# First edge loop of a four-layer graph network: inverse deviations by ACT's root and a Newton step on DVE, radial layers four steps apart

## The chip, the cores and the metric

One core of one Trainium2 chip runs the whole program. The metric is the device time in microseconds of one execution, lower is better. The engines named below are PE (matrix products and transposes), ACT (activations and copies), DVE (element-wise work), POOL (element-wise work, and here above all the engine that issues indirect gathers) and SP (issues plain transfers). Each engine runs its instructions in order, and they wait for one another through semaphores.

## The reference

Four message-passing layers run over a graph of 6,250 nodes and 100,000 edges, each followed by a residual sum and a norm. The change lies in the first one. For each edge its message is the sum of a row of the source node's table and a row of the target node's; the weights of the message's parts come out of a small radial network of the edge's 64 features, with a layer norm behind each of its two hidden layers:

```python
def _ln(x, g, b):
    xc = x - x.mean(-1, keepdims=True)
    return xc * jax.lax.rsqrt(jnp.square(xc).mean(-1, keepdims=True) + EPS) * g + b
...
ms = src_s[edge_src] + dst_s[edge_dst]
mv = src_v[edge_src] + dst_v[edge_dst]
h = jax.nn.silu(_ln(edge_scalars @ rw1 + rb1, rg1, rbe1))
h = jax.nn.silu(_ln(h @ rw2 + rb2, rg2, rbe2))
w = h @ rw3 + roff
```

The `rsqrt` in `_ln` is what the change computes in another way. From `w`, `ms`, `mv` and the edge's direction five products are built, put through a linear map, and give the attention logits and the values of the edge.

## The kernel before

The edges are cut into 196 macros (`NM`) of 512 edges: 4 tiles (`TM`) of 128 edges on the partitions. `layer0_edges` runs one software-pipelined loop over them. In step n each engine works on a different macro: the first hidden layer of macro n, its second one `LAG` = 3 steps later, the weights `w` of macro n - 6 (`WEIGHTS`), the products of macro n - 7, and so on to macro n - 11 (`LAST`). `steps` writes out the first steps, a hardware loop of four steps a turn, and the last ones; `i_of(skew)` tells which macro a part handles in a step, or none. So a number of fill steps at the start do radial work without gathers. Each engine's order is that in which its `body` is written.

What the parts do in a step, by the lines of the profile:

- SP loads the features `es` (L837) and the gather indices `ix` (L728), clears accumulators (L554) and stores values (L849). Before loading indices it waits until the gathers that used the buffer have landed.
- POOL issues eight gathers (L738, four of source rows into `gs`, four of target rows into `gd`; two buffers each), and then computes the inverse deviations (L867): `var` to the power -0.5 on 128 x 8 numbers, since the two hidden layers in flight (four tiles each) are normed together.
- PE turns and maps four tiles (L677, L687 to L689); between the second and the third it computes both hidden layers into `psH` (L928 from `es`; L932 and L936 from `h1`, for which it waits on ACT's Silus); then it turns the normed `hn` (L958) and multiplies `h2` into the weights `psW` (L966).
- ACT applies the two Silus to the turned `hn` (L879, L881), a tanh (L886), and copies PE's results out (L707, L713); between the second and third tile it squares `psH` into `sq` (L893) and copies it to `raw` (L895).
- DVE sums the squares to `var` (L987), multiplies `raw` by the inverse deviations into `hn` (L993, waits for POOL's power), scales the next `var` (L998), adds the gathered rows to `msg` (L1003), forms the products (L1042 to L1055), the cross products (L602 to L612) and the logits (L1008, L1017, L1026, L1031).

The mean is subtracted by the weights already, so only the variance is left to compute. The `var` that POOL reads in a step is DVE's of the same step:

```python
pool.wait_ge(sem("var"), 2 * j + 2)
wait(pool, sem("hn"), j - 1)
nc.gpsimd.tensor_tensor(rstd[u][:, :], var[u][:, :], W["half"][:, 0:2 * TM], ALU.pow).then_inc(sem("rstd"), 1)
```

Of the kernel before, what the change touches and what calls it, by code (L numbers as in the profile page):

```python
# [17 lines left out]
ALU = mybir.AluOpType  # L18
ACT = mybir.ActivationFunctionType
AX = mybir.AxisListType  # L20
# [548 lines left out]
def load_directions(nc, S, D, norm):  # L569

    vec, dirs = S.sb("vec", [P, ET, 3]), S.sb("dirs", [P, ET, 5])
    loaded, scaled = S.sem("vec_loaded"), S.sem("dirs")

    def sp_part(sp):
        sp.dma_start(vec[:, :, :], D["edge_attr_3"].rearrange("p (t c) -> p t c", c=3)).then_inc(loaded, 16)

    def dve_part(dve):
        dve.wait_ge(loaded, 16)
        nc.vector.tensor_tensor(dirs[:, :, 0:3], vec[:, :, :], bcast(norm[:, :], 2, 3), ALU.mult).then_inc(scaled, 1)
        nc.vector.tensor_tensor(dirs[:, :, 3:5], vec[:, :, 0:2], bcast(norm[:, :], 2, 2), ALU.mult).then_inc(scaled, 1)  # L580
        dve.wait_ge(scaled, 2)

    return dirs, sp_part, dve_part
# [213 lines left out]
def layer0_edges(nc, W, D, logits):  # L797


    LAG = 3  # L800
    WEIGHTS, PRODUCT, TURN, CROSS, LAST = *range(2 * LAG, 2 * LAG + 3), 2 * LAG + 4, 2 * LAG + 5
    RING = 4
    with ExitStack() as ctx:
        S = Names(nc, ctx, "e0")
        sem = S.sem
        dirs, sp_dirs, dve_dirs = load_directions(nc, S, D, W["norm"][0])
# [5 lines left out]
        raw, sq = pair("raw", [P, 2 * TM, 64]), pair("sq", [P, 2 * TM, 64])  # L812
        var, rstd = pair("var", [P, 2 * TM]), pair("rstd", [P, 2 * TM])
# [43 lines left out]
        def _(pool):  # L857
            def body(i_of_ring):
# [4 lines left out]
                if c := i_of(1, LAG):  # L863
                    j, u, _ = c
                    pool.wait_ge(sem("var"), 2 * j + 2)
                    wait(pool, sem("hn"), j - 1)
                    nc.gpsimd.tensor_tensor(rstd[u][:, :], var[u][:, :], W["half"][:, 0:2 * TM], ALU.pow).then_inc(sem("rstd"), 1)  # L867
# [4 lines left out]
        def _(act):  # L872
            def body(i_of_ring):
                i_of = by_two(i_of_ring)
                if c := i_of(LAG, LAG):
# [12 lines left out]
                def hidden():  # L888
                    if c := i_of(0, LAG):
# [3 lines left out]
                        nc.scalar.activation(sq[u][:, :, :], psH[:, :, :], ACT.Square)  # L893
                        wait(act, sem("hn"), j - 1)
# [78 lines left out]
        def _(dve):  # L973
# [7 lines left out]
            def body(i_of_ring):  # L981
                i_of = by_two(i_of_ring)
                if c := i_of(1, LAG):
                    j, u, _ = c
                    dve.wait_ge(sem("raw"), j + 1)
                    wait(dve, sem("rstd"), j - 1)
                    nc.vector.tensor_reduce(var[u][:, :], sq[u][:, :, :], AX.X, ALU.add).then_inc(sem("var"), 1)  # L987
                if c := i_of(LAG - 1, LAG):
                    j, u, _ = c
                    dve.wait_ge(sem("rstd"), j + 1)  # L990
                    wait(dve, sem("turned_h"), j - 1)
                    for n in range(2):
                        last = tt(hn[u][:, :, 1 - n, :], raw[u][:, TM * n:TM * n + TM, :], bcast(rstd[u][:, TM * n:TM * n + TM], 2, 64), ALU.mult)  # L993
                    last.then_inc(sem("hn"), 1)
                if c := i_of(1, LAG):
                    j, u, _ = c
                    dve.wait_ge(sem("var"), 2 * j + 1)
                    nc.vector.tensor_scalar(var[u][:, :], var[u][:, :], 1.0 / 64, 1e-5, ALU.mult, ALU.add).then_inc(sem("var"), 1)  # L998
                if m := i_of(PRODUCT):
# [3 lines left out]
                    tt(msg[:, :, :], gs[u][:, :, :], gd[u][:, :, :], ALU.add).then_inc(sem("msg"), 1)  # L1003
                if m := i_of(LAST):
# [4 lines left out]
                                                   op1=ALU.mult).then_inc(sem("leaky_a"), 1)  # L1009
                if m := i_of(PRODUCT):  # L1010
                    i, u, j = m
                    dve_products(nc, dve, i, psW, msg, msg, prod, dot, F[u], dirs_of(dirs, i, 0, 3), S,
                                 (sem("msg"), i + 1), (sem("lin_turned"), (i - 1) * TM))
                if m := i_of(LAST):
# [1818 lines left out]
```

## Time and profile before

| | us |
|---|---|
| time, median of 3 executions (lowest, highest) | 11961.54 (11959.34, 11985.71) |
| profiled execution: its own time | 11989.91 |
| profiled execution: span, first to last instruction | 11988.1 |
| busy in the span: PE | 9525.0 (79%) |
| busy in the span: DVE | 8523.0 (71%) |
| busy in the span: POOL | 8073.9 (67%) |
| busy in the span: ACT | 4590.6 (38%) |
| first edge loop: first and last power on POOL start at | 340.1 and 2775.8 |

The shares are averages over some ten stages with different limits. The changed loop takes about a fifth of the span; what it is worth is read from that stretch alone. The profile names an instruction by engine, line, operation and tiles (without buffer numbers), and puts the idle time ahead of an instruction down to whoever ended it; "issue" means that nothing the profile shows was waited for. A matrix instruction's end is modelled, so a busy PE may still run at a lower granted clock.

### The profile page before, as it was taken

How to read it: one execution, taken by the hardware profiler on the slowest of the kernel's cores; microseconds unless marked ns; L12 is line 12 of the kernel's file. 1: busy time of each engine (PE TensorE's matmuls, PEld its weight loads, DVE VectorE, ACT ScalarE, POOL GpSimd, SP SyncE). 2: the span in 40 equal slices, each digit the busy share in tenths (PEclk: the TensorE clock that was granted, in tenths of full speed). 3: DMA queues.
4: the chain of work that ended last, by engine and by line, in shares of the span. 5: the costliest groups of instructions: out<-in, count | busy, mean ns of one | idle time of the engine just before them, and what ended most of it. 6: DMA issues, size and time to landing. Idle time of an engine off the chain costs nothing. (4 is left out here: it accounts for less than half of the span.)

```text
span 11988.1 us, 244701 instructions
## 1 busy us (share of the span) xinstructions
PE 9525.0 (79%) x55109; PEld 8240.6 (69%) x55109; DVE 8523.0 (71%) x21245; ACT 4590.6 (38%) x11584; POOL 8073.9 (67%) x8212
## 2 busy tenths in 40 slices
PE   2899899983565599999999648888888465899995
PEld 1788888882554588888888547777777354666664
DVE  4577777778773355555555559999999876688873
ACT  1455455552002233333333236666666200344431
POOL 4788888873662378888888437777777364577760
PEclk7777777776896578788788669999999797799995
DMA  3455555553660155555555433333333374233331
GB/s 94 87 99 100 99 99 100 99 99 106 174 184 18 27 83 86 86 86 86 86 86 86 89 85 92 92 92 92 92 92 92 90 183 116 73 104 103 104 96 42
DMA packets 1350645, 1137.94 MB, mean 95 GB/s; under 512 B 558798, under 2 KB 1147330, under 8 KB 1349894
## 3 DMA queue, kind: packets, MB, share of 16 engines
q0 software_dynamic: 347904, 478.51, 21.3%
q1 hardware_dynamic: 854716, 646.96, 21.1%
q10 hardware_dynamic: 147914, 11.21, 0.9%
q8 instruction: 43, 0.70, 0.0%
q14 instruction: 68, 0.56, 0.0%
HBM read 767.61 MB, written 368.33 MB: 95 GB/s over the span
## 5 line engine op out<-in xcount | busy, mean ns | idle before, releaser
L738 POOL DMA_INDIRECT e_gd<-tab_dst,e_ix x1568 | 1728.6, 1102 | 477.7 <-issue 477.4
L738 POOL DMA_INDIRECT e_gs<-tab_src,e_ix x1568 | 1642.0, 1047 | 517.1 <-issue 452.8
L677 PE MATMUL e_psF<-w_ident,e_F 128*128 128x128 f32 x6272 | 1253.9, 308 | 245.3 <-ACT e_F L1980 229.6
L789 POOL DMA_INDIRECT acc<-e_sums,e_row x784 | 1259.4, 1606 | 261.5 <-issue 171.8
L707 ACT ACTIVATE e_FT<-e_psF 128x384 f32<-128x384 f32 (+1 forms) x2352 | 1073.7, 456 | 582.2 <-PE e_psF L677 563.0
L1546 PE MATMUL s_psS<-s_wv,s_hot 128*128 128x168 f32 (+1 forms) x3904 | 720.1, 333 | 594.8 <-POOL s_wv L1504 567.7
L1624 PEld LDWEIGHTS e_psS<-e_same,e_rows 128*128 128x128 f32 x6272 | 966.5, 239 | 302.0 <-issue 295.6
L1624 PE MATMUL e_psS<-e_same,e_rows 128*128 128x128 f32 x6272 | 1078.1, 334 | 94.0 <-DVE e_same L763 92.5
L1798 POOL DMA_INDIRECT e_g<-tab_src,e_er x976 | 936.4, 959 | 279.4 <-issue 229.5
L677 PEld LDWEIGHTS e_psF<-w_ident,e_F 128*128 128x128 f32 x6272 | 865.3, 165 | 376.8 <-issue 339.9
L1546 PEld LDWEIGHTS s_psS<-s_wv,s_hot 128*128 128x128 f32 x3904 | 611.5, 205 | 703.0 <-issue 489.3
L738 POOL DMA_INDIRECT e_g<-tab_src,e_ix x784 | 815.2, 1040 | 249.2 <-issue 198.1
L713 ACT ACTIVATE e_O<-e_psO 128x352 f32<-128x352 f32 (+1 forms) x1568 | 692.9, 442 | 380.6 <-PE e_psO L689 203.7
L1710 DVE TENSOR_TENSOR e_prod<-e_g,e_dirs 128x384 f32<-128x384 f32 x196 | 109.4, 558 | 1005.1 <-DMA e_g<-tab_src,e_ix 1005.1
L1679 ACT ACTIVATE e_turned<-e_psS 128x512 f32<-128x512 f32 x784 | 468.1, 597 | 703.8 <-PE e_psS L1624 693.5
L2291 POOL TENSOR_TENSOR n_st<-n_st,w_half 128x8 f32<-128x8 f32 x70 | 113.4, 1637 | 884.0 <-DVE n_st L2715 735.4
L1634 PE MATMUL e_psP<-w_l_out_v,e_turned 128*128 128x32 f32 x4704 | 703.3, 290 | 0.0
L1836 PE MATMUL e_psS<-e_rows,e_hot 128*128 128x384 f32 x1952 | 696.7, 500 | 0.8 <-DVE e_total L1903 0.8
L1634 PEld LDWEIGHTS e_psP<-w_l_out_v,e_turned 128*128 128x128 f32 x4704 | 688.7, 220 | 0.0
L1468 POOL TENSOR_TENSOR s_wv<-s_val,s_pb 128x128 f32<-128x128 f32 x976 | 614.1, 648 | 0.0
L2400 ACT ACTIVATE n_sT<-n_psA 64x512 f32<-64x512 f32 x70 | 41.4, 592 | 1470.0 <-PE n_psA L2305 1444.7
L1684 ACT ACTIVATE e_sums<-e_psP 128x192 f32<-128x192 f32 x784 | 259.6, 331 | 837.1 <-PE e_psP L1634 793.5
(492 smaller groups left out, 26119.8 us busy)
## 6 DMA issues: line engine op xcount, KB each, us to landing
s_val<-val SPq DMA_DIRECT2D x488, 320.0 KB
val<-e_O SPq DMA_DIRECT2D x392, 320.0 KB
e_krow<-in_src_t SPq DMA_DIRECT2D x196, 256.0 KB
sums<-e_total SPq DMA_DIRECT2D x244, 192.0 KB, 2.0
e_es<-in_es SPq DMA_DIRECT2D x196, 130.0 KB
e_gs<-tab_src,e_ix POOLq DMA_INDIRECT x1568
e_gd<-tab_dst,e_ix POOLq DMA_INDIRECT x1568
e_es<-in_es SPq DMA_DIRECT2D x196, 128.0 KB
```

What stands on the lines that cost most here:

```text
L677: last = nc.tensor.transpose(psF[:, P * g:P * g + P], F[:, k, P * g:P * g + P], ident[:, :])
L707: nc.scalar.activation(FT[:, k, :], psF[:, 0:width], ACT.Copy).then_inc(S.sem(tag + "_FT"), 1)
L713: nc.scalar.activation(O[:, k, :], o[:, 0:width], ACT.Copy).then_inc(S.sem(tag + "_O"), 1)
L738: pool.indirect_dma_start(into[t][u][:, k, :], None, tables[t], bass.IndirectOffsetOnAxis(ix[u][:, t, k:k + 1], 0))\
L789: pool.indirect_dma_start(acc[k], bass.IndirectOffsetOnAxis(T["row"][u][:, k:k + 1], 0), T["sums"][u][:, k, :], None, compute_op=ALU.add). ...
L1468: return tt(heads(wv), heads(val), bcast(pb[u][:, :, :], 3, n // H), ALU.mult)
L1546: last = nc.tensor.matmul(psS[u][:, 0:width], hot[u][:, k, :], wv[u][:, k, :], start=(k == 0), stop=(k == TM - 1))
L1624: last = nc.tensor.matmul(psS[:, k % 2, P * c:P * c + P], rows[u][:, k, P * c:P * c + P], T["same"][u][:, k, :], start=True, stop=True, sk ...
L1634: last = nc.tensor.matmul(o[:, 96 + C1 * d:96 + C1 * d + C1], f[:, P * d + P:P * d + 2 * P], W["l1_out_v"][:, :], start=True, stop=True, s ...
L1679: nc.scalar.activation(turned[k % 2][:, :], psS[:, k % 2, :], ACT.Copy).then_inc(sem("moved"), 1)
L1798: pool.indirect_dma_start(g[u % ROWS4][:, k, :], None, D["tab_src"], bass.IndirectOffsetOnAxis(er[u][:, k, 12:13].bitcast(I32), 0))\
L1836: last = nc.tensor.matmul(psS[u % 2][:, 0:width], hot[u % 2][:, k, :], rows[u % 2][:, k, :], start=(k == 0), stop=(k == TM - 1))
```

## The change

In the first edge loop the power on POOL is gone. In its place ACT takes the square root of two macros' variances at a time (128 x 16), in every second step and at the top of the step; DVE takes the reciprocal and improves it by one Newton step, r (1.5 - 0.5 var r r), in four small instructions spread among its others. Scaling `raw` into `hn` moves behind the message products. `LAG` goes from 3 to 4, so every later stage comes later too, and `LAST` is 13 instead of 11; `raw` gets four buffers, and `var` and `rstd` hold two macros each. The vectors of the directions are loaded into the memory of the logits, which are not written yet.

```diff
@@ -566,9 +566,9 @@
 F2_X, F2_W = 96, 256
 
 
-def load_directions(nc, S, D, norm):
-
-    vec, dirs = S.sb("vec", [P, ET, 3]), S.sb("dirs", [P, ET, 5])
+def load_directions(nc, S, D, norm, vec=None):
+
+    vec, dirs = S.sb("vec", [P, ET, 3]) if vec is None else vec, S.sb("dirs", [P, ET, 5])
     loaded, scaled = S.sem("vec_loaded"), S.sem("dirs")
 
     def sp_part(sp):
@@ -797,20 +797,22 @@
 def layer0_edges(nc, W, D, logits):
 
 
-    LAG = 3
+    LAG = 4
+    ROOT, SCALE = 2, LAG - 1
     WEIGHTS, PRODUCT, TURN, CROSS, LAST = *range(2 * LAG, 2 * LAG + 3), 2 * LAG + 4, 2 * LAG + 5
     RING = 4
     with ExitStack() as ctx:
         S = Names(nc, ctx, "e0")
         sem = S.sem
-        dirs, sp_dirs, dve_dirs = load_directions(nc, S, D, W["norm"][0])
+        vec = logits[:, :, :].rearrange("p t h -> p (t h)")[:, 0:3 * ET].rearrange("p (t c) -> p t c", c=3)
+        dirs, sp_dirs, dve_dirs = load_directions(nc, S, D, W["norm"][0], vec)
         pair = lambda name, shape: [S.sb(f"{name}{u}", shape) for u in range(2)]
         es = pair("es", [65, ME])
         ix = [S.sb(f"ix{u}", [P, 2, TM], I32) for u in range(2)]
         gs, gd = pair("gs", [P, TM, CX]), pair("gd", [P, TM, CX])
 
-        raw, sq = pair("raw", [P, 2 * TM, 64]), pair("sq", [P, 2 * TM, 64])
-        var, rstd = pair("var", [P, 2 * TM]), pair("rstd", [P, 2 * TM])
+        raw, sq = [S.sb(f"raw{u}", [P, 2 * TM, 64]) for u in range(RING)], pair("sq", [P, 2 * TM, 64])
+        var, root, rstd, part = (pair(name, [P, 2, 2 * TM]) for name in ("var", "root", "rstd", "part"))
         hn = pair("hn", [P, TM, 2, 64])
         h1, h2 = pair("h1", [P, ME]), pair("h2", [65, ME])
         one = S.sb("one", [1, P])
@@ -860,11 +862,6 @@
                 if m := i_of(WEIGHTS):
 
                     pool_gather(nc, pool, *m, ix, (D["tab_src"], D["tab_dst"]), (gs, gd), S, (sem("msg"), m[0] - 1))
-                if c := i_of(1, LAG):
-                    j, u, _ = c
-                    pool.wait_ge(sem("var"), 2 * j + 2)
-                    wait(pool, sem("hn"), j - 1)
-                    nc.gpsimd.tensor_tensor(rstd[u][:, :], var[u][:, :], W["half"][:, 0:2 * TM], ALU.pow).then_inc(sem("rstd"), 1)
 
             steps(pool, NM, LAST, body, RING)
 
@@ -872,6 +869,12 @@
         def _(act):
             def body(i_of_ring):
                 i_of = by_two(i_of_ring)
+                if (c := i_of_ring(ROOT, LAG)) and c[1] % 2 == 1:
+                    j, u, quad = c
+                    n, two = u // 2, 2 * quad + u // 2
+                    act.wait_ge(sem("var"), 2 * j + 2)
+                    wait(act, sem("recip"), two - 1)
+                    nc.scalar.activation(root[n][:, :, :], var[n][:, :, :], ACT.Sqrt).then_inc(sem("root"), 1)
                 if c := i_of(LAG, LAG):
                     j, u, _ = c
                     act.wait_ge(sem("turned_h"), j + 1)
@@ -886,12 +889,12 @@
                     nc.scalar.activation(th[:, :, :], xb[:, :, :], ACT.Tanh, scale=0.5).then_inc(sem("th"), 1)
 
                 def hidden():
-                    if c := i_of(0, LAG):
+                    if c := i_of_ring(0, LAG):
                         j, u, _ = c
                         act.wait_ge(sem("pre"), j + 1)
                         wait(act, sem("var"), 2 * j - 2)
-                        nc.scalar.activation(sq[u][:, :, :], psH[:, :, :], ACT.Square)
-                        wait(act, sem("hn"), j - 1)
+                        nc.scalar.activation(sq[u % 2][:, :, :], psH[:, :, :], ACT.Square)
+                        wait(act, sem("hn"), j - RING + 1)
                         nc.scalar.activation(raw[u][:, :, :], psH[:, :, :], ACT.Copy).then_inc(sem("raw"), 1)
 
                 for k in range(TM):
@@ -980,37 +983,55 @@
 
             def body(i_of_ring):
                 i_of = by_two(i_of_ring)
-                if c := i_of(1, LAG):
+                rooted = i_of_ring(ROOT, LAG)
+                rooted = rooted if rooted and rooted[1] % 2 == 1 else None
+                if c := i_of_ring(1, LAG):
                     j, u, _ = c
                     dve.wait_ge(sem("raw"), j + 1)
-                    wait(dve, sem("rstd"), j - 1)
-                    nc.vector.tensor_reduce(var[u][:, :], sq[u][:, :, :], AX.X, ALU.add).then_inc(sem("var"), 1)
-                if c := i_of(LAG - 1, LAG):
-                    j, u, _ = c
-                    dve.wait_ge(sem("rstd"), j + 1)
-                    wait(dve, sem("turned_h"), j - 1)
-                    for n in range(2):
-                        last = tt(hn[u][:, :, 1 - n, :], raw[u][:, TM * n:TM * n + TM, :], bcast(rstd[u][:, TM * n:TM * n + TM], 2, 64), ALU.mult)
-                    last.then_inc(sem("hn"), 1)
-                if c := i_of(1, LAG):
+                    nc.vector.tensor_reduce(var[u // 2][:, u % 2, :], sq[u % 2][:, :, :], AX.X, ALU.add).then_inc(sem("var"), 1)
+                if c := rooted:
+                    n, two = c[1] // 2, 2 * c[2] + c[1] // 2
+                    dve.wait_ge(sem("root"), two + 1)
+                    nc.vector.reciprocal(rstd[n][:, :, :], root[n][:, :, :]).then_inc(sem("recip"), 1)
+                if c := i_of_ring(1, LAG):
                     j, u, _ = c
                     dve.wait_ge(sem("var"), 2 * j + 1)
-                    nc.vector.tensor_scalar(var[u][:, :], var[u][:, :], 1.0 / 64, 1e-5, ALU.mult, ALU.add).then_inc(sem("var"), 1)
+                    v = var[u // 2][:, u % 2, :]
+                    nc.vector.tensor_scalar(v, v, 1.0 / 64, 1e-5, ALU.mult, ALU.add).then_inc(sem("var"), 1)
+                if c := rooted:
+                    dve.wait_ge(sem("recip"), two + 1)
+                    tt(part[n][:, :, :], rstd[n][:, :, :], rstd[n][:, :, :], ALU.mult).then_inc(sem("squared"), 1)
                 if m := i_of(PRODUCT):
                     i, u, j = m
                     dve.wait_ge(sem(f"gathered{u}"), (j + 1) * 16 * 2 * TM)
                     wait(dve, sem("products"), i)
                     tt(msg[:, :, :], gs[u][:, :, :], gd[u][:, :, :], ALU.add).then_inc(sem("msg"), 1)
+                if c := rooted:
+                    dve.wait_ge(sem("squared"), two + 1)
+                    nc.vector.scalar_tensor_tensor(out=part[n][:, :, :], in0=part[n][:, :, :], scalar=-0.5, in1=var[n][:, :, :], op0=ALU.mult,
+                                                   op1=ALU.mult).then_inc(sem("parted"), 1)
                 if m := i_of(LAST):
 
                     i, u, j = m
                     dve.wait_ge(sem("th"), i + 1)
                     nc.vector.scalar_tensor_tensor(out=xb[:, :, :], in0=th[:, :, :], scalar=1.5, in1=xb[:, :, :], op0=ALU.add,
                                                    op1=ALU.mult).then_inc(sem("leaky_a"), 1)
+                if c := rooted:
+                    dve.wait_ge(sem("parted"), two + 1)
+                    nc.vector.scalar_tensor_tensor(out=rstd[n][:, :, :], in0=part[n][:, :, :], scalar=1.5, in1=rstd[n][:, :, :], op0=ALU.add,
+                                                   op1=ALU.mult).then_inc(sem("rstd"), 1)
                 if m := i_of(PRODUCT):
                     i, u, j = m
                     dve_products(nc, dve, i, psW, msg, msg, prod, dot, F[u], dirs_of(dirs, i, 0, 3), S,
                                  (sem("msg"), i + 1), (sem("lin_turned"), (i - 1) * TM))
+                if c := i_of_ring(SCALE, LAG):
+                    j, u, quad = c
+                    dve.wait_ge(sem("rstd"), 2 * quad + u // 2 + 1)
+                    wait(dve, sem("turned_h"), j - 1)
+                    for n in range(2):
+                        last = tt(hn[u % 2][:, :, 1 - n, :], raw[u][:, TM * n:TM * n + TM, :],
+                                  bcast(rstd[u // 2][:, u % 2, TM * n:TM * n + TM], 2, 64), ALU.mult)
+                    last.then_inc(sem("hn"), 1)
                 if m := i_of(LAST):
                     i, u, j = m
                     dve.wait_ge(sem("leaky_a"), 2 * i + 1)
```

What stands in the engines' queues: POOL in the hardware loop, the end of one step, before (first fence) and after (second). `e_gs` and `e_gd` are the gathered rows, L867 is the power; rows of registers and ISA belong to waits.

```order
L78 REGISTER_ALU
L738 DMA e_gs<-tab_src,e_ix 128x160 x4
L738 DMA e_gd<-tab_dst,e_ix 128x160 x4
L865 ISA
L72 REGISTER_ALU
L867 TENSOR_TENSOR e_rstd<-e_var,w_half 128x8
```

```order
L78 REGISTER_ALU
L738 DMA e_gs<-tab_src,e_ix 128x160 x4
L738 DMA e_gd<-tab_dst,e_ix 128x160 x4
L106 REGISTER_ALU
L106 COMPARE_AND_BRANCH
```

POOL's queue in the loop holds gathers alone; the last two rows are the branch of the hardware loop.

DVE in the hardware loop, the start of a step, before (first fence) and after, in a step with a root (second). `e_root` is ACT's square root, `e_part` the Newton step's product.

```order
L987 TENSOR_REDUCE e_var<-e_sq 128x8
L990 REGISTER_ALU
L72 REGISTER_ALU
L993 TENSOR_TENSOR e_hn<-e_raw,e_rstd 128x4x64 x2
L997 ISA
L998 TENSOR_SCALAR e_var<-e_var 128x8
L1001 ISA
L72 ISA
L1003 TENSOR_TENSOR e_msg<-e_gs,e_gd 128x640
```

```order
L991 TENSOR_REDUCE e_var<-e_sq 128x8
L994 REGISTER_ALU
L995 RECIPROCAL e_rstd<-e_root 128x16
L998 ISA
L1000 TENSOR_SCALAR e_var<-e_var 128x8
L1003 TENSOR_TENSOR e_part<-e_rstd 128x16
L1006 ISA
L72 REGISTER_ALU
L1008 TENSOR_TENSOR e_msg<-e_gs,e_gd 128x640
L1011 SCALAR_TENSOR_TENSOR e_part<-e_part,e_var 128x16
L1017 SCALAR_TENSOR_TENSOR e_xb<-e_th,e_xb 128x256
L1021 SCALAR_TENSOR_TENSOR e_rstd<-e_part,e_rstd 128x16
```

The product `e_hn` left this place; it now follows the message products, as L1032. Four small instructions came in.

ACT in the hardware loop, the top of a step, before (first fence) and after, in a step with a root (second). `e_h` are the Silus of the radial layers, `e_th` the tanh.

```order
L72 REGISTER_ALU
L879 ACTIVATE e_h<-e_psT,w_l_rbe,w_l_rg 64x512
L72 REGISTER_ALU
L881 ACTIVATE e_h<-e_psT,w_l_rbe,w_l_rg 64x512
L884 ISA
L72 REGISTER_ALU
L886 ACTIVATE e_th<-e_xb 128x256
```

```order
L875 ISA
L72 REGISTER_ALU
L877 ACT_TABLE_LOAD
L877 ACTIVATE e_root<-e_var 128x16
L880 REGISTER_ALU
L72 REGISTER_ALU
L882 ACT_TABLE_LOAD
L882 ACTIVATE e_h<-e_psT,w_l_rbe,w_l_rg 64x512
L72 REGISTER_ALU
L884 ACTIVATE e_h<-e_psT,w_l_rbe,w_l_rg 64x512
L889 ACTIVATE e_th<-e_xb 128x256
```

The root with its table stands ahead of the Silus, and the Silus' table is loaded again behind it; in the steps between, the top of the step is as before.

## Rows read from the trace of the kernel before

**Rows 1.** Windows: stretch: its length, busy us (instructions) of each engine, PEclk, DMA, GB/s

```profile
500.00:2700.00 2200.00, 1990.92 (x11651) 1853.44 (x11650) 1701.20 (x4246) 1121.68 (x2295) 1769.88 (x1591) 0.79 0.54 99
...
964.43:974.91 10.48, 10.48 (x67) 9.93 (x67) 7.93 (x21) 6.21 (x13) 8.50 (x8) 0.83 0.27 65
930.57:943.47 12.90, 11.80 (x67) 11.10 (x67) 8.29 (x22) 6.60 (x13) 10.56 (x10) 0.76 0.66 121
870.66:879.37 8.71, 8.71 (x69) 8.19 (x67) 8.03 (x22) 5.95 (x13) 7.24 (x7) 1.00 0.55 104
```

**Rows 2.** Waits, 500 to 2700 us: who waited for whom: us, times, longest

```profile
DVE e_hn L993 <- POOL e_rstd L867: 413.0, 170, 3.2
...
PE e_psH L928 <- DMA e_es<-in_es: 137.5, 51, 6.2
```

**Rows 3.** Groups on POOL, 500 to 2700 us: count, busy us, mean ns, idle before

```profile
L738 POOL DMA_INDIRECT e_gs<-tab_src,e_ix x708 | 743.7, 1050 | 210.9 <-issue 210.3 <-DVE e_var L998 0.6
L738 POOL DMA_INDIRECT e_gd<-tab_dst,e_ix x707 | 732.1, 1036 | 215.4 <-issue 215.1 <-DMA e_ix<-in_dst 0.3
```

**Rows 4.** POOL's power by its line, 500 to 2700 us: ns, first and last start

```profile
L867 POOL TENSOR_TENSOR e_rstd<-e_var,w_half x176: 1666/1674/1743, 510.9 to 2689.6; 128x8 f32<-128x8 f32 x176
```

**Rows 5.** POOL in order of time: start us, duration us, instruction, idle before

```profile
1516.70 0.95 POOL L738 DMA_INDIRECT e_gd<-tab_dst,e_ix  x1 [0.30 <-issue]
1517.67 1.67 POOL L867 TENSOR_TENSOR e_rstd<-e_var,w_half 128x8 f32<-128x8 f32 x1
1519.54 1.16 POOL L738 DMA_INDIRECT e_gs<-tab_src,e_ix  x1 [0.19 <-issue]
```

**Rows 6.** DVE in order of time, one step

```profile
1507.08 0.76 DVE L993 TENSOR_TENSOR e_hn<-e_raw,e_rstd 128x256 f32<-128x256 f32 x2 [1.96 <-POOL e_rstd L867]
...
1516.10 0.68 DVE L987 TENSOR_REDUCE e_var<-e_sq 128x8 f32<-128x512 f32 x1
1519.38 0.76 DVE L993 TENSOR_TENSOR e_hn<-e_raw,e_rstd 128x256 f32<-128x256 f32 x2 [2.60 <-POOL e_rstd L867]
```

**Rows 7.** Layer 2's edge loop: its sum of gathered rows, first and last start

```profile
L2092 DVE TENSOR_TENSOR e_msg<-e_gs,e_gd x196: 808/817/857, 7092.3 to 9322.0; 128x640 f32<-128x640 f32 x196
```

**Rows 8.** Groups of small instructions elsewhere in the program: mean ns

```profile
L2563 DVE RECIPROCAL n_den<-n_den 128x16 f32<-128x16 f32 x14 | 2.6, 224 | 0.0
L2133 DVE TENSOR_TENSOR logits<-e_lsum,e_O 128x16 f32 x180 | 29.2, 162 | 0.0
...
L2468 ACT ACTIVATE n3x_whole_t<-n3x_ang 128x8 f32<-128x8 f32 x14 | 2.9, 208 | 146.0 <-DVEq L2677 146.0
```

**Rows 9.** ACT in order of time at its table load in this loop

```profile
348.28 0.59 ACT L895 ACTIVATE e_raw<-e_psH 128x512 f32<-128x512 f32 x1
348.89 1.28 ACT L879 ACT_TABLE_LOAD   x1
350.18 0.77 ACT L879 ACTIVATE e_h<-e_psT,w_l_rbe,w_l_rg 64x512 f32<-64x512 f32 x1
```

**Rows 10.** ACT in order of time, from the end of one step

```profile
1514.92 0.47 ACT L713 ACTIVATE e_O<-e_psO 128x352 f32<-128x352 f32 x1 [0.84 <-PE e_psO L689]
1515.59 0.77 ACT L879 ACTIVATE e_h<-e_psT,w_l_rbe,w_l_rg 64x512 f32<-64x512 f32 x1 [0.20 <-PE e_psT L958]
...
1521.75 0.60 ACT L893 ACTIVATE e_sq<-e_psH 128x512 f32<-128x512 f32 x1 [2.14 <-PE e_psH L936]
```

**Rows 11.** PE in order of time in the same step

```profile
1519.90 0.69 PE L932 MATMUL e_psH<-w_l_rb,e_one 1*128 1x256 f32 x2
...
1525.14 0.76 PE L958 MATMUL e_psT<-w_ident,e_hn 128*128 128x128 f32 x4
```

**Rows 12.** POOL in order of time in a fill step of the loop

```profile
345.50 1.64 POOL L867 TENSOR_TENSOR e_rstd<-e_var,w_half 128x8 f32<-128x8 f32 x1 [3.74 <-DVE e_var L998]
```

## The prediction

> **What bounds the kernel now.** The change touches one stage of many, the first edge loop, so the shares of the whole span say nothing about it. I read it in four views: busy time of the engines in a stretch well inside the loop, the groups of POOL, POOL's order of time over the end of one step, and the table of waits.
>
> In the stretch from 500 to 2700 us PE looks like the bound: 1990.92 of 2200 us busy, against 1769.88 on POOL [rows 1]. But PE still waits in it, 137.5 us for the edge features `e_es` alone [rows 2], while POOL's idle time is put down to "issue", 210.9 and 215.4 us before its gathers [rows 3]: it waits for nobody, it needs 0.30 us between two gathers. Add the powers, which come once a step: 176 of them stand in the stretch, and the first starts at 510.9, the last at 2689.6 us [rows 4], so **a step takes 2178.7/175 = 12.45 us**. POOL fills it: 8 gathers of (1.050 + 0.298) and (1.036 + 0.304) us [rows 3] are 4 x 1.348 + 4 x 1.340 = 10.75 us, and the power takes what is left. The order of time shows the seam [rows 5]: a gather at 1516.70, the power at 1517.67, the next gather at 1519.54. From gather to gather that is 2.84 us; without a power between, it would be 0.95 + 0.30 = 1.25 us. So the power costs POOL **1.58 us** of each step (its 1.67 us, and the gaps change a little).
>
> The others have room. DVE's step begins to repeat at `e_hn` 1507.08; its last instruction before the next wait ends at 1516.10 + 0.68 = 1516.78, and then it is idle for 2.60 us until the power is done [rows 6]. So DVE works 9.70 us and waits for the rest, 413.0 us in 170 waits [rows 2]. PE, when it waits for nothing, does a step in 10.48 us at a granted clock of 0.83, and in 8.71 us at 1.00; a step with a wait of 1.10 us took 12.90 us at 0.76 [rows 1]. That is: PE is slower after it has waited.
>
> **The change part by part.** *POOL* loses the power and keeps 8 gathers: 12.45 - 1.58 = 10.87 us a step by its own queue. Unhindered gathers would take 8 x 1.25 = 10.00 us; they are slower on the mean (1.05 against 0.95 us) already, while DVE works beside them, and will go on being so, since DVE's work stays. The other loop with eight gathers a step and no power (layer 2) runs at (9322.0 - 7092.3)/195 = 11.43 us [rows 7], with a longer DVE program; so gathers alone certainly go faster than 12.45.
>
> *DVE* gets, once in two steps, a reciprocal of 16 columns (0.224 us) and three small products of 16 columns (0.162 us each by the nearest row) [rows 8]: 0.71 us by their full durations, half of it per step, 0.36. Since independent neighbours overlap, 0.2 is as likely. DVE's step becomes 9.9 to 10.06 us: under POOL's 10.87. The wait for the power goes; a wait for the root takes its place only in odd steps. The root is issued at the top of ACT's step, from a variance that DVE finished a step earlier, so I take that wait as zero; behind it in DVE's queue would stand the whole step.
>
> *ACT* gets, once in two steps, a root and two table loads, because Silu and the root don't share a table: 1.283 + 0.21 + 1.283 = 2.78 us [rows 8, 9], where an ACTIVATE of 8 columns took 0.208. In the trace a load begins when the activation ahead of it ends (348.28 + 0.59 = 348.87, load at 348.89) and the Silu follows at 350.18: nothing but the 1.28 us. The sequence stands ahead of the Silus. Is there cover? ACT's last copy of a step ends at 1514.92 + 0.47 = 1515.39, and the Silu starts at 1515.59 [rows 10]. With the change it starts at 1515.39 + 2.78 = 1518.17, 2.58 late, and two Silus of 0.77 end at 1519.7 instead of 1517.15. PE's first instruction that needs them, L932, stands at 1519.90 [rows 11]: just not late. ACT then makes the time up, since it was idle for 2.14 us ahead of the square at 1521.75 [rows 10]. So I cost the two table loads at **zero for PE at 10.48 us a step**; if PE runs at full clock, a few tenths in two steps show. Without that cover the price is 2.78/2 = 1.39 us a step.
>
> The Trainium skill ("ScalarE: Activation LUTs", section "What ACT_TABLE_LOAD costs") speaks against this change: it gives about 2.66 us for each switch to another set, of which some 1.38 us are a drain. By that a pair would be about 5.5 us instead of 2.78 (an estimate from that page). The trace shows the load and no drain around it, and the row decides here; its rule is one of the rivals below.
>
> *PE* has the same instructions; L958 (the turn of `e_hn`) waits for a product that now stands behind DVE's message products. Before, `e_hn` came right after the variance; now about eight instructions of 0.2 to 0.6 us stand ahead. From DVE's start at 1516.10 [rows 6] I put its end at some 6.3 us, that is 1522.4, and PE's L958 stood at 1525.14 [rows 11]: 2.7 us of room.
>
> *Fill.* Four steps between the radial layers instead of three make the loop two steps longer, and the added ones are of the early kind without gathers: 1.64 + 3.74 = 5.4 us each [rows 12], 10.8 us in all. The directions' vectors are loaded into another tensor at the same size: nothing.
>
> *The sum.* POOL's 10.87, PE's 10.48 and DVE's 10.0 lie so close that they will not overlap perfectly. PE's room against POOL falls from 1.97 to 0.39 us a step; a PE step after a wait costs 12.90 - 10.48 = 2.4 us more, and if one in ten of these isn't absorbed, that is 0.24. I take **11.10 us a step** (ends: 10.48, PE's own, and 11.88, PE with the whole 1.39 added). There are 194 steps with both a power and gathers: 194 x (12.45 - 11.10) = 262, less 10.8 of fill, is 251 us. The profiled execution took 11989.9 us, so it would become 11739; the median of the runs before, 11961.5, lies 28 us lower, and from it I get **11710 us**.
>
> **Rivals.**
> 1. *The table loads reach PE.* ACT's cover at L932 is 0.2 us wide. If each switch costs twice its row, ACT is 5.3 late, PE stalls some 2.6 us in two steps, and a step is 10.48 + 1.3 = 11.78: gain 194 x 0.67 - 11 = 119, 11843 us. If there is no cover at all, 10.48 + 1.39 = 11.88 and 11862 us. For it: PE is in order, and L932 waits for the Silus. Against: the 2.14 us that ACT is idle in each step, and no gap beside the loads that are in the trace. The doubled switch is close to what "ScalarE: Activation LUTs" of the Trainium skill states.
> 2. *Slower: PE waits in every step and its clock falls.* Place: L958, which now waits for an `e_hn` behind DVE's products, and so behind the gathers' landing. If PE is idle there for about 1.1 us each step, the row for such a step is 12.90 us at a clock of 0.76 [rows 1]. That is 0.45 over today's: 194 x 0.45 + 11 = 98 us, 12060 us. It decides from a PE step over 12.45. Against: PE in arrears doesn't wait, and steps without a wait take 10.48 in series; it needs a wait in nearly every step.
> 3. *More than POOL's floor.* Gathers that run unhindered and a PE at 10.48: 194 x 1.97 - 11 = 371, 11590 us. Against: DVE works in more of POOL's time than before.
> 4. *No effect.* The power's place in POOL is filled by another wait, on landing gathers or on `e_msg`. POOL's row for it in this stretch is small and layer 2's loop keeps 11.43 [rows 7]; 11961 us.
>
> **How the numbers follow.** Forecast (step of 10.87 to 11.4, 11666 to 11768 us) 0.60; rival 1 (11768 to 11865) 0.15; rival 2 0.09; rival 3 (below 11666) 0.11; rival 4 0.05. A range from 11640 to 11865 leaves out rivals 2 and 4 and the lower half of rival 3, some 0.2. A measurement of this kernel can tell about 0.2%, 24 us, from no change: faster 0.86, same 0.05, slower 0.09.
>
> **What would show it.** Right: no power on POOL in this loop, gathers 1.25 to 1.45 us apart without a break, a step of about 11.1 us by the starts of `e_msg`; DVE's wait for `e_rstd` gone from the waits; about 200 table loads of 1.28 us without gaps. The ACT step: if PE waits for `e_h` at L932 by more than 0.3 us a pair, the cover was wrong. The PE step: waits for `e_hn` at L958 and a granted clock under 0.79 would mean rival 2. The forecast is wrong if a step takes over 11.4 us, or under 10.87.

## The result, and the profile after

| | before | after |
|---|---|---|
| median of 8 executions, us (lowest, highest) | 11961.47 (11951.10, 11985.71) | 11701.19 (11679.92, 11711.59) |
| profiled execution, us | 11989.91 | 11700.39 |
| first edge loop: first and last `e_msg` start, us | 378.2, 2801.1 | 393.3, 2539.4 |
| that loop, us a step | 12.43 | 11.01 |

The ratio is 0.9779 [0.9769, 0.979]. Between the two profiled executions lie 289.5 us: the loop's last `e_msg` starts 261.7 us earlier, close to the 260.3 us between the medians. The other 27.8 us lie outside the loop; the profiled execution of before was 28 us over its median. The message sums of all 196 macros, before and after (ns least, median, most; first and last start):

```profile
L1003 DVE TENSOR_TENSOR e_msg<-e_gs,e_gd x196: 812/818/836, 378.2 to 2801.1; 128x640 f32<-128x640 f32 x196
L1008 DVE TENSOR_TENSOR e_msg<-e_gs,e_gd x196: 815/825/895, 393.3 to 2539.4; 128x640 f32<-128x640 f32 x196
```

The same views as before, of the changed kernel. First the window inside the loop (columns as in [rows 1]):

```profile
500.00:2450.00 1950.00, 1850.87 (x11653) 1734.35 (x11652) 1752.17 (x4597) 1338.43 (x2564) 1485.01 (x1411) 0.84 0.59 112
```

The groups of POOL in it, which answer to [rows 3]; the power [rows 4] has no successor:

```profile
L738 POOL DMA_INDIRECT e_gs<-tab_src,e_ix x704 | 744.6, 1058 | 249.9 <-issue 242.9 <-DMA e_ix<-in_dst 7.0
L738 POOL DMA_INDIRECT e_gd<-tab_dst,e_ix x707 | 741.3, 1049 | 215.4 <-issue 212.0 <-DVE e_msg L1008 2.4 <-DMA e_ix<-in_dst 0.9
```

The step, by the same line inside the window:

```profile
L1008 DVE TENSOR_TENSOR e_msg<-e_gs,e_gd x177: 824/825/895, 499.5 to 2441.6; 128x640 f32<-128x640 f32 x177
```

1942.1/176 = 11.03 us. POOL's row gives the same: 4 x (1.058 + 0.355) + 4 x (1.049 + 0.305) = 11.07. Its busy and idle time add up to 1950 us, and of the idle time only some 10 us are put down to another engine or a transfer: **POOL's queue paces the loop still, now with gathers alone.**

The waits in the stretch (who for whom: us, times, longest), in place of [rows 2]:

```profile
DVE e_msg L1008 <- DMA e_gd<-tab_dst,e_ix: 103.8, 80, 4.9
...
PE e_psH L931 <- DMA e_es<-in_es: 48.6, 25, 5.0
DVE e_xb L1017 <- ACT e_th L889: 45.6, 49, 1.8
PE e_psT L961 <- DVE e_hn L1032: 40.9, 33, 3.4
DVE e_rstd L995 <- ACT e_root L877: 10.9, 9, 3.5
...
PE e_psH L935 <- ACT e_h L884: 5.4, 30, 0.2
```

DVE's 413.0 us of waiting for the power have become 10.9 us for the root. PE's wait for the Silus, the cover that the prediction called 0.2 us wide, is 5.4 us in all. The two table loads, in ACT's order of time (start, duration):

```profile
1511.37 0.47 ACT L713 ACTIVATE e_O<-e_psO 128x352 f32<-128x352 f32 x1 [0.76 <-PE e_psO L689]
1511.85 1.28 ACT L877 ACT_TABLE_LOAD   x1
1513.14 0.22 ACT L877 ACTIVATE e_root<-e_var 128x16 f32<-128x16 f32 x1
1513.38 1.28 ACT L882 ACT_TABLE_LOAD   x1
1514.67 0.77 ACT L882 ACTIVATE e_h<-e_psT,w_l_rbe,w_l_rg 64x512 f32<-64x512 f32 x1
1515.46 0.77 ACT L884 ACTIVATE e_h<-e_psT,w_l_rbe,w_l_rg 64x512 f32<-64x512 f32 x1
```

From the first load's start to the Silu's it is 2.82 us, 2.78 predicted. The second Silu ends at 1516.23, and PE's L935 starts at 1516.70. The Trainium skill ("ScalarE: Activation LUTs", section "What ACT_TABLE_LOAD costs") gives some 2.66 us a switch, of which 1.38 are a drain; no such gap stands in these rows, so the measurement decides for 1.28 us.

### The profile page after: what moved, and what is told of

It reads as the page before. It is cut to its first block and busy times, and to the rows that moved or that the text cites. A ratio compares the mean times of both kernels' runs of the same rounds, so it can differ in the third digit from the quotient of the medians.

```text
span 11698.7 us, 245272 instructions
## 1 busy us (share of the span) xinstructions
PE 9370.8 (80%) x55129; PEld 8118.1 (69%) x55129; DVE 8583.5 (73%) x21649; ACT 4818.3 (41%) x11887; POOL 7745.0 (66%) x8013
## 5 line engine op out<-in xcount | busy, mean ns | idle before, releaser
L677 PE MATMUL e_psF<-w_ident,e_F 128*128 128x128 f32 x6272 | 1227.0, 303 | 244.0 <-ACT e_F L2001 233.5
L1819 POOL DMA_INDIRECT e_g<-tab_src,e_er x976 | 1001.1, 1026 | 279.8 <-issue 259.8
```

Of the source, the lines that this page charges most:

```text
L677: last = nc.tensor.transpose(psF[:, P * g:P * g + P], F[:, k, P * g:P * g + P], ident[:, :])
L1819: pool.indirect_dma_start(g[u % ROWS4][:, k, :], None, D["tab_src"], bass.IndirectOffsetOnAxis(er[u][:, k, 12:13].bitcast(I32), 0))\
```

## The experiments

The theory: the loop goes at the pace of POOL's queue, the power was 1.58 us of it, and root, loads and Newton step are covered. The rival: the gain comes or goes on another engine, by ACT's table loads, DVE's added work, or PE's waits and clock. Every ratio is to the kernel before, beside which each was run; "step" is that of a stretch inside the loop.

**1. The power back on POOL, its result unused.**

```diff
+                if c := i_of_ring(1, LAG):
+                    j, u, _ = c
+                    pool.wait_ge(sem("var"), 2 * j + 2)
+                    wait(pool, sem("power"), j - 1)
+                    nc.gpsimd.tensor_tensor(unused[u % 2][:, :], var[u // 2][:, u % 2, :], W["half"][:, 0:2 * TM], ALU.pow).then_inc(sem("power"), 1)
```

> The changed kernel with one thing put back: POOL computes a power of 128 x 8 variances behind its eight gathers in each step, as before, into a tile that nobody reads. DVE and ACT keep the new root, so no engine waits for the power. Theory (the gain is POOL's time in its queue): POOL's step grows by the power's 1.58 to 1.67 us to some 12.5 us, and the whole gain is lost: 11940 to 12010 us. Rival (the gain is that DVE no longer waits for the power, a matter of latency): nobody waits here, so the time stays at 11700 to 11730 us.

Measured: 12058.54 us, 1.0087 [1.0061, 1.0113], a step of 12.82 us. The rival's figure is out: the power's place on POOL is worth the whole gain. But it is slower than the theory allowed, and than before. POOL's groups of this run, 500 to 2400 us:

```profile
L738 POOL DMA_INDIRECT e_gs<-tab_src,e_ix x592 | 661.2, 1117 | 163.2 <-issue 162.9 <-DMA e_ix<-in_dst 0.3
L738 POOL DMA_INDIRECT e_gd<-tab_dst,e_ix x594 | 643.0, 1082 | 181.0 <-issue 173.7 <-DVE e_var L1007 7.3
L870 POOL TENSOR_TENSOR e_unused<-e_var,w_half 128x8 f32<-128x8 f32 x149 | 249.6, 1675 | 3.3
```

POOL is without a break again, and it is the gathers that are longer: 1.117 and 1.082 us against 1.050 and 1.036 [rows 3], 4 x (0.067 + 0.046) = 0.45 us a step. Against that some 0.08 us a step of pauses are gone, which leaves the measured 12.82 - 12.45 = 0.37. The section on the hardware below takes up both.

**2. No root, no table loads, no Newton step** (inverse deviations constant), and **3. the kernel before without its power** (constant as well; layers still three steps apart).

```diff
-                    nc.scalar.activation(root[n][:, :, :], var[n][:, :, :], ACT.Sqrt).then_inc(sem("root"), 1)
...
-                rooted = rooted if rooted and rooted[1] % 2 == 1 else None
+                rooted = None
```

```diff
-                    nc.gpsimd.tensor_tensor(rstd[u][:, :], var[u][:, :], W["half"][:, 0:2 * TM], ALU.pow).then_inc(sem("rstd"), 1)
```

> The changed kernel without what it added on ACT and DVE: no root, no table loads, no reciprocal and no Newton step; the inverse deviation is a constant 1 (the radial layers are not normed). Theory (all of this lies beside POOL's gathers): 0 to 25 us less than the change, 11675 to 11700 us. Rival (the table loads reach PE with a part of their 1.39 us a step): 60 to 270 us less, 11430 to 11640 us.

> The kernel before without POOL's power; the inverse deviation is a constant 1 (the radial layers are not normed), and the radial layers stay three steps apart. What is left is the kernel before with POOL's eight gathers alone. Theory: 194 x (12.45 - 11.03) = 275 us less than before, about 11685 us, that is the changed kernel without its 10.8 us of fill and with nothing lost to root and Newton step; its difference to the kernel without a root at four steps is the fill, about 11 us. Rival (the four steps of distance themselves bring part of the gain): the time stays above 11760 us.

Measured: 11712.24 us, 0.9775 [0.9762, 0.9788], and 11682.10 us, 0.9758 [0.9745, 0.9772]; both run 10.93 us a step by the starts of the first gather of each step, over the whole loop. Taking the whole new computation away gains nothing in time that can be told from the change (0.9779); the first median is some 12 us above the theory's range. So root, two loads and four small products are all but free where they stand: by the same starts the change takes 11.05 us a step, and the difference of 0.12 is no more than the spread of steps among kernels that all compute a root (10.8 to 11.1, eighth to eleventh run). Both kernels do 10.93 without any power, so hn's place and the distance of the layers cost no time per step either; the first of them starts its gathers 11.5 us later (368.7 and 357.2 us) and its last step's 11.1 us later. That is the price of the two added fill steps. The two profiled executions differ by 12.7 us in all; the medians differ by 30, and these traces don't show where the rest of that lies.

**4. Four table loads in place of two** (a second root and a one-column tanh ahead of the root).

```diff
+                    nc.scalar.activation(more[0][:, :, :], var[n][:, :, :], ACT.Sqrt)
+                    nc.scalar.activation(more[1][:, 0, 0:1], W["half"][:, 0:1], ACT.Tanh)
                     nc.scalar.activation(root[n][:, :, :], var[n][:, :, :], ACT.Sqrt).then_inc(sem("root"), 1)
```

> The changed kernel with ACT's switch doubled: at the top of a step with a root, ACT computes the root into a spare tile, then a tanh of one column, then the root proper, so that four table loads stand there instead of two. ACT is later by 2 x 1.28 + 0.22 + 0.2 = some 3.0 us in every second step. Theory (two loads are covered, by 0.2 to 0.5 us and no more): the Silus come some 2.5 us too late for PE's L935 in two steps; PE has about 0.5 us a step of room against POOL, so 0.5 to 1.0 us a step are left, 100 to 190 us more than the change: 11800 to 11890 us. Rival (ACT has room for any such delay, since DVE and PE are ahead by a step): 11700 to 11730 us.

Measured: 12056.95 us, 1.0079 [1.0048, 1.011], a step of 12.80 us: 356 us lost, more than either expected. The added sequence is 3.0 us a pair of steps by its rows, the loss (12.80 - 11.03) x 2 = 3.5. The waits of this run, 500 to 2400 us:

```profile
POOL e_gs L738 <- DVE e_msg L1011: 359.9, 137, 3.6
DVE e_rstd L998 <- ACT e_root L880: 257.1, 74, 3.5
...
PE e_psH L938 <- ACT e_h L887: 217.6, 75, 3.2
...
DVE e_xb L1020 <- ACT e_th L892: 130.6, 75, 1.8
```

POOL waits now, for a message sum that is late; both DVE and PE wait for ACT. Which of the two carries the delay, this run doesn't tell.

**5. Four loads, DVE's dependent work moved back**, and **6. four loads behind the Silus.** The fifth takes DVE's waits away as far as possible and leaves PE's; the sixth takes PE's wait for the Silus away and leaves DVE's.

```diff
+                if m := i_of(PRODUCT):
...
+                if c := rooted:
...
+                    dve.wait_ge(sem("root"), two + 1)
+                    nc.vector.reciprocal(rstd[n][:, :, :], root[n][:, :, :]).then_inc(sem("recip"), 1)
...
+                if m := i_of(LAST):
+                    dve.wait_ge(sem("th"), i + 1)
```

```diff
-                if (c := i_of_ring(ROOT, LAG)) and c[1] % 2 == 1:
...
                         .then_inc(sem("h"), 1)
+                if (c := i_of_ring(ROOT, LAG)) and c[1] % 2 == 1:
```

> The kernel with four table loads a pair of steps, but on DVE the reciprocal and its Newton step stand behind the products, and the tanh's use behind the scaling of hn. PE's wait for the late Silus stays as it was. Theory, DVE's own waits set that kernel's time: it waited 257 + 131 us for the root and the tanh in 1900 us, 5.2 us a pair, where its work takes some 20 us of a pair. Moved back, these waits are covered by the products, and the step falls to 11.0 to 11.3 us: 11690 to 11800. Rival, PE's wait of 2.9 us a pair for the Silus and a lower clock behind it set the time: the step stays at 12.6 to 12.8, 12000 to 12070.

> The kernel with four table loads a pair of steps, with root and added loads put behind the two Silus, so that PE gets these as early as in steps without a root. The root ends some 1.5 us later than with the loads ahead of the Silus, the tanh as late as there. Theory, DVE's own waits set the time: DVE waits some 5 us of a pair for the root and less than 1 for the tanh, and the step is 12.6 to 12.9 us: 11990 to 12090. Rival, PE's wait for the Silus sets the time: it is gone, 11680 to 11740.

Measured: 12047.16 us, 1.0057 [1.0041, 1.0072], and 11889.18 us, 0.9929 [0.9914, 0.9944]. The theory that DVE's waits alone set the time falls: with DVE's waits for ACT down from 387.7 to 162.5 us the step is 12.82 us, as before that edit. The waits of the fifth, 500 to 2400 us:

```profile
POOL e_gs L738 <- DVE e_msg L1004: 393.0, 147, 5.1
...
PE e_psH L938 <- ACT e_h L887: 218.4, 74, 4.1
...
DVE e_xb L1036 <- ACT e_th L892: 103.0, 74, 1.4
DVE e_F L1072 <- PE e_psW L972: 100.4, 75, 2.0
...
DVE e_rstd L1012 <- ACT e_root L880: 59.5, 64, 2.0
```

DVE waits 59.5 us for the root instead of 257.1, but then 100.4 for PE's weights: it is PE that is late. And of the sixth:

```profile
DVE e_rstd L998 <- ACT e_root L888: 249.6, 78, 3.4
...
PE e_psF L677 <- ACT e_FT L707: 186.5, 78, 2.4
...
POOL e_gs L738 <- DVE e_msg L1011: 180.6, 72, 3.0
```

Here DVE waits as long for the root as in the fourth, and the step is 11.95 us: about half the loss is gone with PE's wait for the Silus. What is left goes with a new wait of PE, 186.5 us for the copies that ACT makes behind the loads. So the delay seems to go round between PE and ACT: PE's maps, ACT's last copy, loads, Silus, PE's second hidden layer. ACT's order of time in the fifth shows one round:

```profile
1504.07 0.77 ACT L887 ACTIVATE e_h<-e_psT,w_l_rbe,w_l_rg 64x512 f32<-64x512 f32 x1
...
1522.72 0.47 ACT L713 ACTIVATE e_O<-e_psO 128x352 f32<-128x352 f32 x1 [0.84 <-PE e_psO L689]
1523.20 1.28 ACT L878 ACT_TABLE_LOAD   x1
...
1529.83 0.77 ACT L887 ACTIVATE e_h<-e_psT,w_l_rbe,w_l_rg 64x512 f32<-64x512 f32 x1
```

From the Silus' end at 1504.84 to ACT's last copy for PE are 18.4 us, and 7.4 more to the next pair's Silus: 25.8, two steps of that run. In the sixth DVE's wait for the root may carry a part as well; no run took both away.

PE's clock falls with it: 0.77 in the windows of the fourth and fifth, 0.79 in the sixth, 0.84 in the change. PE's busy time per step shows what goes with that: 1682.39 us in 148.5 steps of the fourth is 11.3 us, and 1850.87 in 176.8 steps of the change 10.5; this 0.86 and the wait of 217.6/148.5 = 1.47 us for the Silus are more than the step's loss of 1.77, since PE's other idle time, 0.56 us a step in the change, went.

**7. Half the gathers** (no rows of the target nodes; the message is the source row added to itself).

```diff
+                    for k in range(TM):
+                        pool.indirect_dma_start(gs[u][:, k, :], None, D["tab_src"], bass.IndirectOffsetOnAxis(ix[u][:, 0, k:k + 1], 0))\
+                            .then_inc(sem(f"gathered{u}"), 16)
...
+                    tt(msg[:, :, :], gs[u][:, :, :], gs[u][:, :, :], ALU.add).then_inc(sem("msg"), 1)
```

> The changed kernel with the four gathers of target rows left out in the first edge loop (the message is the sum of the source row with itself): POOL has four gathers a step, about 5.4 us. Theory (POOL's queue is still the bound at about 11.0 us a step, PE at 10.48 and DVE at some 10.1 come next): a step of 10.2 to 10.6 us, so 80 to 160 us less than the change: 11540 to 11620 us. Rival (PE, which waits for the clock and for ACT, is already the bound): no change, 11690 to 11710 us. Second rival (POOL alone was holding everything and PE reaches its 8.7 us at full clock): limited by DVE at 10.0, 11500 us.

Measured: 11568.30 us, 0.9673 [0.9647, 0.9699], a step of 10.26 us. POOL has lost half its work and the loop gains 0.77 us a step only: the next bound is close. Its window (columns as above):

```profile
500.00:2400.00 1900.00, 1858.10 (x12180) 1746.93 (x12178) 1826.03 (x4808) 1399.87 (x2679) 765.63 (x740) 0.87 0.38 87
```

PE is busy for 98% of it and DVE for 96%, and POOL waits 955.1 us for DVE's `e_msg`. Which of the two holds the step, this run doesn't tell.

**8. A root for each macro, in every step** (two loads a step instead of two in two steps), once beside the kernel before and once beside **9. the change itself again**.

```diff
-                if (c := i_of_ring(ROOT, LAG)) and c[1] % 2 == 1:
+                if c := i_of_ring(ROOT, LAG):
...
-                    nc.scalar.activation(root[n][:, :, :], var[n][:, :, :], ACT.Sqrt).then_inc(sem("root"), 1)
+                    nc.scalar.activation(root[n][:, h, :], var[n][:, h, :], ACT.Sqrt).then_inc(sem("root"), 1)
```

> The changed kernel with the root taken for each macro by itself (128 x 8) in every step instead of for two in every second one: two table loads a step, and the four small DVE instructions in every step. Theory (each step has its own cover for 2.78 us on ACT, and DVE goes from some 10.1 to 10.4 us, still under POOL's 11.0): 0 to 50 us more than the change, 11700 to 11750 us. Rival (the cover comes from the free step in between): 1.39 us a step more, up to 270 us, 11850 to 11970 us.

> A root for each macro in every step, beside the change itself. In the first comparison with the kernel before it took 11682 us and 10.75 us a step, where the change took 11701 and 11.03. If that gain is real, it comes out 15 to 35 us below the change here; if it was chance, within 10 us of it.

> The change as it is, beside the next kernel: 11690 to 11715 us, step 11.0 us.

Measured: 11682.46 us, 0.9758 [0.9745, 0.9771]; then 11678.25 us, 0.9751 [0.9738, 0.9765], beside 11698.04 us, 0.9771 [0.9758, 0.9785], for the change. Twice as many table loads are not slower; the theory had allowed for 0 to 50 us more. Side by side the five executions of each don't overlap (11664.29 to 11683.03, and 11691.93 to 11717.89), so the gain of 20 us looks real, though the intervals of the ratios do overlap. POOL's groups of its second run show where it is:

```profile
L738 POOL DMA_INDIRECT e_gs<-tab_src,e_ix x699 | 719.2, 1029 | 254.2 <-issue 240.2 <-DMA e_ix<-in_dst 11.0 <-DVE e_msg L1007 3.0
L738 POOL DMA_INDIRECT e_gd<-tab_dst,e_ix x700 | 714.3, 1020 | 213.3 <-issue 209.6 <-DVE e_msg L1007 3.4 <-DMA e_ix<-in_dst 0.3
```

Gathers of 1.029 and 1.020 us, against 1.064 and 1.045 in the change's run beside it: 0.24 us a step on POOL, where the steps differ by 0.23 (10.85 and 11.08).

**10. The change with hn scaled ahead of the products**, and **11. the same with a root in every step.**

```diff
-                if m := i_of(PRODUCT):
...
                 if c := i_of_ring(SCALE, LAG):
...
                     last.then_inc(sem("hn"), 1)
+                if m := i_of(PRODUCT):
...
```

> The change with hn scaled ahead of the message products, not behind them: this undoes one part of it. PE gets hn some 4 us earlier in a step, and the products come 0.7 us later. Theory, POOL's gathers and its pauses pace the loop, and PE's waits for hn (41 us of 1950) cost nothing: within 10 us of the change, 11690 to 11715, with the waits for hn gone. Rival, these waits are part of the step: 20 to 40 us less, 11660 to 11680, and a step of 10.8 to 10.9.

> A root for each macro in every step, and hn scaled ahead of the products. With PE's waits for hn free, as the theory has it, the time is that of the root in every step, 11670 to 11690, a step of 10.75 to 10.85. If the waits count, 11640 to 11665.

Measured: 11710.94 us, 0.9777 [0.9764, 0.9791], and 11693.53 us, 0.9761 [0.9748, 0.9775]. PE's wait for `e_hn` is gone from the tenth's table of waits, and the time is that of the change: these 40.9 us cost nothing. The eleventh, 3.5 us above the theory's range, brings nothing over the eighth, which remains the fastest that computes everything.

## Why the prediction was right, point by point

*POOL's queue bounds the loop.* Shown: with the power's place given back to POOL the gain is gone (first run), and with the new computation taken out no time is gained (second). The power was predicted at 1.58 us a step; taking it from the kernel before alone brought 12.42 - 10.93 = 1.49 by the starts of the first gathers (third).

*The step, 11.10 predicted.* It measured 11.03 in the stretch and 11.01 over the loop. **The floor was right, its allowance was put on the wrong engine.** The 0.24 us over POOL's 10.87 were to come from cold PE steps that are not absorbed. POOL never waits for PE in this loop; what lies over the floor is on POOL itself. Gathers grew from 8.34 to 8.43 us a step, and POOL has pauses of its own, below, of some 0.18 us a step; in the trace of before they come at the same count of gathers, but only 6 of 13 places show one (1.7 to 3.7 us, some 0.08 us a step), the others a gap of 0.30 to 0.40 us. The two growths, 0.09 and 0.10, fit the 0.16 measured over the floor. That they were of the size of an allowance made for PE was luck.

*Table loads covered.* Right, and tighter than it looks: 5.4 us of PE's waiting in the whole stretch, while 3.0 us more in a pair cost everything (fourth run). Rival 1 had the place right and the price too low: it put an uncovered 2.78 us at 1.39 us a step; an uncovered 3.0 measured 1.77, and PE's granted clock fell from 0.84 to 0.77 with it.

*DVE.* The small instructions took 0.243, 0.176, 0.168 and 0.170 us, 0.76 a pair, 0.71 predicted. Its wait for the root was costed at zero and is 10.9 us in nine waits, and it got a wait for the tanh, 45.6 us, of which the prediction did not speak; neither reaches POOL.

*hn behind the products.* The step "2.7 us of room" did not hold for every step: PE waits for `e_hn` in 33 of 177. It costs nothing (tenth run), because POOL, not PE, paces the loop. Rival 2 asked for 1.1 us of waiting in every step, and there is a stretch that has it, five waits of up to 1.4 us in 60 us. Its row, and that of the 30 us behind it:

```profile
1050.00:1110.00 60.00, 53.16 (x391) 48.80 (x389) 58.03 (x154) 43.03 (x86) 46.59 (x45) 1.00 0.60 118
1110.00:1140.00 30.00, 24.90 (x133) 22.75 (x134) 23.55 (x62) 14.65 (x28) 23.22 (x23) 0.72 0.63 104
```

The clock granted in the first is 1.00, and by PE's starts at L961 the steps take 10.1 to 10.4 us, less than the loop's mean, not 12.90. Behind it the clock falls to 0.72, and two PE steps take 11.7 and 18.1 us, the first with a wait of 2.61 us at its end. So slow PE steps like the rival's do come, but not with every wait, and POOL goes through them without a break: 23 gathers fill 23.22 of those 30 us, and their gaps of 0.30 us the rest.

*Fill.* 10.8 us predicted. The first `e_msg` starts 15.1 us later, the first gather 6.5 (372.1 and 365.6); between the second and third kernel, which differ in the distance of the layers and hn's place, it is 11.5 by the first gather.

*The sum.* 251 us were predicted for the loop, 261.7 measured by the starts of `e_msg`: the step's gain is 194 x (12.45 - 11.03) = 275 us instead of 262, less a fill that is some 4 us longer. Rival 3 is out since gathers don't run unhindered, rival 4 by the first run.

## What to carry to other kernels

Find the queue that never waits in the stage and charge a change by what it takes off that queue; then ask how far the next engine is, here some 0.8 us a step. Cover that is measured in tenths is cover, but it has an end: four table loads in a pair of steps are free when each step has two, and cost all of the gain when one step has all four in a row. Where a queue is paced by the length of its own instructions, look at what is running when they start before calling their mean a constant.

## What the runs showed of the hardware

**A gather's length depends on what DVE does beside it.** I counted the gathers between 500 and 2400 us by the DVE instructions that run beside them. Beside an idle DVE, or beside one that reduces or multiplies with an operand out of PE's results (`e_psW`), all 243 in the change take 0.94 to 0.96 us. Beside a DVE instruction with both inputs in SBUF the other 1131 take 1.076 us on the mean and up to 1.59; the other five traces that were counted show the same parting. The message sum is the worst: all 60 gathers of the change over 1.4 us ran beside it.

What decides is which of the two starts first. In the same 1900 us 654 gathers start while such a DVE instruction has run for 0.05 us and has 0.13 us or more to go; 653 of them end 0.81 to 0.83 us behind the end of that instruction, so the more of it is left, the longer the gather. All 60 over 1.4 us are among them. Of the 97 gathers that start ahead of a message sum and run beside it, 94 take 0.94 to 0.95 us. In the changed kernel one such place, POOL and then DVE:

```profile
1513.52 1.08 POOL L738 DMA_INDIRECT e_gs<-tab_src,e_ix  x1 [0.30 <-issue]
1514.90 1.58 POOL L738 DMA_INDIRECT e_gs<-tab_src,e_ix  x1 [0.30 <-issue]
...
1519.38 0.94 POOL L738 DMA_INDIRECT e_gd<-tab_dst,e_ix  x1 [0.31 <-issue]
```

```profile
1514.83 0.82 DVE L1008 TENSOR_TENSOR e_msg<-e_gs,e_gd 128x640 f32<-128x640 f32 x1
1515.58 0.17 DVE L1011 SCALAR_TENSOR_TENSOR e_part<-e_part,e_var 128x16 f32<-128x16 f32 x1
```

In the first experiment this meets nearly every step: DVE waits for the last gather to land, and then its sum falls on the first gather behind the power.

```profile
1499.46 1.67 POOL L870 TENSOR_TENSOR e_unused<-e_var,w_half 128x8 f32<-128x8 f32 x1
1501.31 1.65 POOL L738 DMA_INDIRECT e_gs<-tab_src,e_ix  x1 [0.18 <-issue]
1503.27 0.95 POOL L738 DMA_INDIRECT e_gs<-tab_src,e_ix  x1 [0.30 <-issue]
```

```profile
1501.24 0.82 DVE L1015 TENSOR_TENSOR e_msg<-e_gs,e_gd 128x640 f32<-128x640 f32 x1 [2.75 <-DMA e_gd<-tab_dst,e_ix]
```

131 of its 1185 gathers, in 148 steps, are over 1.4 us; the kernel before has 4. At some 0.5 us each that is the 0.45 us a step by which that run's gathers are longer than before. The kernel with a root in every step has 29 of 1408 where the change has 60 of 1374, and 35 of 1398 against 64 of 1371 in the two runs side by side. The Trainium skill ("SBUF — State Buffer", section "Who interferes with whom") states that a DVE instruction with two inputs in SBUF contends with a GpSimd instruction that reads SBUF; the counts agree. No run took the sum away from the gathers, so that it is the cause rests on these times; what sets the phase between the two was not tried.

**POOL pauses at every 112th gather, and less or not at all with the power behind the gathers.** In the change the gap is 1.9 to 5.2 us, put down to "issue", and always ahead of the second gather of a step:

```profile
1458.10 1.17 POOL L738 DMA_INDIRECT e_gs<-tab_src,e_ix  x1 [0.30 <-issue]
1461.16 0.94 POOL L738 DMA_INDIRECT e_gs<-tab_src,e_ix  x1 [1.89 <-issue]
```

Thirteen of these are 39.4 us, 35.5 over the usual 0.30: 0.18 us of each of the 196 steps. It goes by count and not by time: with half the gathers it comes after 112 as well, then each 28 steps, some 287 us apart instead of 155. With the power back on POOL (first experiment) the same 13 places show the usual 0.30 or 0.31 us, and the kernel before shows a pause at 6 of them. What POOL does in it, and why the power goes with its absence, the traces don't show.
